# A new order of attention transposes, projections and down products in a two-layer transformer kernel

### What does this kernel compute?

```python
normed = layernorm(x) * (1 + scale) + shift          # per sequence, from cond
q, k, v = split_heads(normed @ Wqkv)
attn = softmax(mask(q @ k.T) * HD ** -0.5)           # causal in layer 0, padding in layer 1
x = x + gate * (merge(attn @ v) @ Wproj + bproj)     # the gate in layer 0 only
normed = layernorm(x) * (1 + scale2) + shift2
x = x + gate2 * (gelu(normed @ W1 + b1) @ W2 + b2)
```

### Which lines change?

The spread reciprocals move from half of `bank_o[0]` (shared with the projection) to half of `bank_o[1]` (shared with the product with the values), and the wait for the projection's reading moves from `spread_recips` to `project`. In the steps 1 to 14 the transposes of a couple come right behind the spread of the couple before, a projection comes right before the next product with the values, and down tiles 1 and 2 are no longer cut in two. VectorE and ScalarE get straight programs in place of loops, in an order for that. In step 0, `product(1)` and `product(2)` come earlier, and VectorE's and ScalarE's orders change.

```diff
-        attn_num = bank_o[1][:, 0:D]
+        attn_num, recipT = bank_o[1][:, 0:D], bank_o[1][:, D:2 * D]
...
# spread_recips
-                if n == 0:
-                    pe.wait_ge(tables_ready, 3)
-                elif t > 0:
-                    wait(pe, *proj_read(n, t))
-                else:
-                    wait(pe, *proj_read(n - 1, NT))
-                    wait(pe, gelu_done, MC * (n - 1) + 3)
...
# project
-                elif n == 0:
+                elif t == 0:
+                    wait(pe, *proj_read(n - 1, NT))
+                    wait(pe, gelu_done, MC * (n - 1) + 3)
+                else:
                     wait(pe, *proj_read(n, t))
...
# TensorE, first_attention (step 0)
                 project(0, 0, 0)
+                product(1)
                 scores(0, 0, 0, 3)
-                product(1)
                 transposes(2)
                 project(0, 0, 1)
+                product(2)
                 transposes_a(1, after_step=0)
-                product(2)
                 transposes(3)
...
# TensorE, steps 1 to 14
-                if st.mlp:
-                    down(m, lm, 0)
+                down(m, lm, 0)
                 both(probs_transposes, 1)
-                if st.mlp:
-                    down(m, lm, 1, 0, 4)
+                down(m, lm, 1)
                 pv(n, 1)
                 spread_recips(n, 1)
-                if st.mlp:
-                    down(m, lm, 1, 4, MC)
+                both(probs_transposes, 2)
+                down(m, lm, 2)
                 project(n, l, 1)
-                both(probs_transposes, 2)
-                if st.mlp:
-                    down(m, lm, 2, 0, 4)
                 pv(n, 2)
                 spread_recips(n, 2)
-                if st.mlp:
-                    down(m, lm, 2, 4, MC)
+                both(probs_transposes, 3)
+                transposes_a(st.nxt[0], after_step=n)
+                down(m, lm, 3, 0, 4)
                 project(n, l, 2)
-                for s in (6, 7):
-                    probs_transposes(n, s)
-                if st.nxt:
-                    transposes_a(st.nxt[0], after_step=n)
-                if st.mlp:
-                    down(m, lm, 3, 0, 4)
                 pv(n, 3)
                 spread_recips(n, 3)
...
# VectorE, step 0
-                divide(0, 0)
                 row_sums(0, 1)
                 recips(0, 1)
+                divide(0, 0)
...
# VectorE, steps 1 to 14, the new straight order (the loop over g is gone)
+                row_sums(n, 1)
+                recips(n, 1)
+                row_sums(n, 2)
+                recips(n, 2)
+                divide(n, 1)
+                add_down(m, lm, bm, 0)
+                tile_stats_a(n + 1, NT - 1)
+                for part in range(2):
+                    variances_a(n + 1, part)
+                row_sums(n, 3)
+                recips(n, 3)
+                add_down(m, lm, bm, 1)
+                normalise_a(n + 1, m)
+                add_projection(n, l, b, 1)
+                tile_stats_m(n, 1)
+                divide(n, 2)
+                if st.nxt[1] == 1:
+                    pad_mask(st.nxt[0], st.nxt[2])
+                modulate_a(*st.nxt, m)
+                add_projection(n, l, b, 2)
+                tile_stats_m(n, 2)
+                divide(n, 3)
+                rest(n + 1, hi_done_a, lo_done_a)
+                variances_m(n, 0)
+                add_down(m, lm, bm, 2)
+                add_projection(n, l, b, 3)
...
# ScalarE, step 0 (tables_l1 now comes ahead of read_spread(0, 0))
+                widen(0, 1)
+                read_probsT(0, 2)
+                read_probsT(0, 3)
+                read_spread(0, 1)
+                exps(0, 4)
+                exps(0, 5)
+                widen(0, 2)
+                read_probsT(0, 4)
+                read_probsT(0, 5)
+                read_spread(0, 2)
+                exps(0, 6)
+                exps(0, 7)
+                modulated_hi(1, mod_add_a, hi_done_a)
+                read_probsT(0, 6)
+                read_probsT(0, 7)
+                widen(0, 3)
+                read_spread(0, 3)
```

More of the change, by code:

```diff
@@ L226, in up_bank @@
             return bank_o[c - 2] if c in (2, 3) else bank_l[c % 2]
-        def recip_bank(n):
-            return (bank_l[0] if n == 0 else bank_o[0])[:, D:2 * D]
         def down_bank(m, t):
@@ L455, in spread_recips @@
                 wait(pe, spread_ready, NT * n + t)
-                if n == 0:
-                    pe.wait_ge(tables_ready, 3)
-                elif t > 0:
-                    wait(pe, *proj_read(n, t))
-                else:
-                    wait(pe, *proj_read(n - 1, NT))
-                    wait(pe, gelu_done, MC * (n - 1) + 3)
                 for s in range(2):
-                    mm = pe.transpose(recip_bank(n)[:, s * P:(s + 1) * P], wide[:, s * H // 2:(s + 1) * H // 2, :].rearrange("p h d -> p (h d)"), ident[:, :])
+                    mm = pe.transpose(recipT[:, s * P:(s + 1) * P], wide[:, s * H // 2:(s + 1) * H // 2, :].rearrange("p h d -> p (h d)"), ident[:, :])
                 mm.then_inc(spread_done, 1)
@@ L691, in step @@
                     return
-                if st.mlp:
-                    down(m, lm, 0)
+                down(m, lm, 0)
                 both(probs_transposes, 1)
-                if st.mlp:
-                    down(m, lm, 1, 0, 4)
+                down(m, lm, 1)
                 pv(n, 1)
                 spread_recips(n, 1)
-                if st.mlp:
-                    down(m, lm, 1, 4, MC)
+                both(probs_transposes, 2)
+                down(m, lm, 2)
                 project(n, l, 1)
-                both(probs_transposes, 2)
-                if st.mlp:
-                    down(m, lm, 2, 0, 4)
                 pv(n, 2)
                 spread_recips(n, 2)
-                if st.mlp:
-                    down(m, lm, 2, 4, MC)
+                both(probs_transposes, 3)
+                transposes_a(st.nxt[0], after_step=n)
+                down(m, lm, 3, 0, 4)
                 project(n, l, 2)
-                for s in (6, 7):
-                    probs_transposes(n, s)
-                if st.nxt:
-                    transposes_a(st.nxt[0], after_step=n)
-                if st.mlp:
-                    down(m, lm, 3, 0, 4)
                 pv(n, 3)
                 spread_recips(n, 3)
-                if st.mlp:
-                    down(m, lm, 3, 4, MC)
+                down(m, lm, 3, 4, MC)
                 project(n, l, 3)
@@ L961, in first_attention @@
                 divide(0, 1)
+                row_sums(0, 2)
+                recips(0, 2)
                 shift(0, 6)
                 shift(0, 7)
-                row_sums(0, 2)
-                recips(0, 2)
+                divide(0, 2)
                 add_projection(0, 0, 0, 1)
@@ L968, in first_attention @@
                 modulate_a(1, 0, 1)
-                divide(0, 2)
                 row_sums(0, 3)
@@ L974, in first_attention @@
                 tile_stats_m(0, 2)
+                divide(0, 3)
                 variances_m(0, 0)
-                divide(0, 3)
                 add_projection(0, 0, 0, 3)
@@ L1045, in step @@
                     return
[L1047 to L1069, removed]
                 row_sums(n, 0)
@@ L1077, in step @@
                     return
[L1078 to L1101, removed]
+                divide(n, 0)
@@ new lines, in step @@
+                shift(n, 4)
+                shift(n, 5)
+                for t in range(NT - 1):
+                    tile_stats_a(n + 1, t)
+                add_projection(n, l, b, 0)
+                tile_stats_m(n, 0)
+                shift(n, 6)
+                shift(n, 7)
+                row_sums(n, 1)
[5 more added lines that the diff above has]
+                tile_stats_a(n + 1, NT - 1)
@@ L1103, in _ @@
+                tile_stats_m(n, 2)
[4 more added lines that the diff above has]
+                add_projection(n, l, b, 3)
+                tile_stats_m(n, 3)
+                variances_m(n, 1)
+                add_down(m, lm, bm, 3)
             schedule(step)
@@ L1145, in read_spread @@
                 wait(act, attnT_ready, NT * n + t)
-                act.activation(spread[:, :, :].rearrange("p a (s q) -> p s a q", s=2), recip_bank(n).rearrange("p (s a q) -> p s a q", s=2, a=2), ACT.Copy).then_inc(spread_ready, 1)
+                act.activation(spread[:, :, :].rearrange("p a (s q) -> p s a q", s=2), recipT.rearrange("p (s a q) -> p s a q", s=2, a=2), ACT.Copy).then_inc(spread_ready, 1)
             def load_gelu():
@@ L1212, in _, with first_attention @@
             act.wait_ge(zeroed, 1)
+            def first_attention():
+                widen(0, 1)
[15 more added lines that the diff above has]
+                read_spread(0, 3)
             def last_attention(n):
@@ L1275, in step @@
                     exps(n, 3)
+                    tables_l1()
                 read_spread(n, 0)
@@ L1286, in step @@
                     exps(n, 3)
```

(23 more changed lines are left out.)

### Where does the old version spend its time?

How to read it: one execution, slowest core, us unless ns; L and a number is a source line. 1 busy time by engine, 2 the same in 40 slices (tenths; PEclk the granted TensorE clock), 3 DMA queues, 4 the chain that set the end, 5 groups by cost and what they waited for, 6 DMA issues and landing times.

```text
span 839.1 us, 19961 instructions
## 1 busy us (share of the span) xinstructions
PE 812.3 (97%) x7536; PEld 701.0 (84%) x7536; DVE 683.7 (81%) x1584; ACT 519.5 (62%) x972; POOL 398.0 (47%) x432
## 2 busy tenths in 40 slices
PE   8969999999999999999898999999999999999998
PEld 7857888889888898888787879898888989888877
DVE  6787798888979888897888968888787888878851
ACT  3545847476584847648475484756748475674843
POOL 4522927548283663828548291432616143261605
PEclk9979999999999999999999999999999999999999
DMA  9401031030303003030220301001010100100000
GB/s 305 135 1 51 2 100 40 2 101 2 101 2 77 26 2 101 2 101 2 70 62 2 105 1 54 2 3 54 1 55 1 54 3 2 54 2 26 2 26 26
DMA packets 32974, 36.86 MB, mean 44 GB/s; under 512 B 2224, under 2 KB 30640, under 8 KB 32880
## 3 DMA queue, kind: packets, MB, share of 16 engines
q1 hardware_dynamic: 32880, 35.60, 14.4%
HBM read 27.08 MB, written 8.52 MB: 42 GB/s over the span
## 4 chain that ended last, share of the span: by engine, by line
PE 74%; DVE 11%; ACT 7%; issue 5%; POOL 2%; DMA 1%; SPq 0%; ACTq 0%; DVEq 0%; POOLq 0%
PE bank_l L541 18%; PE bank_l L377 8%; PE bank_t L377 7%; PE bank_o L488 6%; PE bank_s L377 5%; PE bank_s L436 5%; PE bank_t L449 5%; PE bank_o L477 5%; PE bank_o L377 4%; PE bank_o L464 3%; ACT hid_full L1156 3%; DVE row_max L842 2%; PE bank_l L515 2%; PE bank_s L431 2%; PE bank_s L363 2%
## 5 line engine op out<-in xcount | busy, mean ns | idle before, releaser
L1375 POOL TENSOR_TENSOR hid_lo<-hid_full,hid_hi 128x512 fp32r<-128x512 f32 x126 | 160.2, 1301 | 82.6 <-ACT hid_hi L1168 82.6
L541 PE MATMUL bank_l<-w_hi,hid_hi 128*128 128x256 f32 x464 | 137.7, 297 | 0.0
L541 PE MATMUL bank_l<-w_lo,hid_hi 128*128 128x256 f32 x464 | 128.6, 277 | 0.0
L541 PE MATMUL bank_l<-w_hi,hid_lo 128*128 128x256 f32 x464 | 128.6, 277 | 0.0
L1131 ACT ACTIVATE probs<-probs 128x512 f32<-128x512 f32 x128 | 75.6, 626 | 48.6 <-DVE probs L845 48.4
L842 DVE TENSOR_REDUCE row_max<-bank_s 128x8 f32<-128x512 f32 x128 | 87.6, 684 | 10.4 <-PE bank_s L436 9.0
L1136 ACT ACTIVATE probsT<-bank_t 128x512 f32<-128x512 f32 x128 | 69.6, 599 | 42.1 <-PE bank_t L449 42.0
L845 DVE TENSOR_TENSOR probs<-bank_s,row_max 128x512 f32<-128x512 f32 x128 | 88.5, 691 | 4.4
L541 PEld LDWEIGHTS bank_l<-w_hi,hid_hi 128*128 128x128 f32 x464 | 87.3, 188 | 1.8
L541 PEld LDWEIGHTS bank_l<-w_lo,hid_hi 128*128 128x128 f32 x464 | 87.7, 189 | 0.0
L541 PEld LDWEIGHTS bank_l<-w_hi,hid_lo 128*128 128x128 f32 x464 | 87.1, 188 | 0.0
(11 more groups left out here) (160 smaller groups left out, 2066.6 us busy)
## 6 DMA issues: line engine op xcount, KB each, us to landing
x_in<-in_x SPq DMA_DIRECT2D x8, 512.0 KB, 6.5
gate_a<-gate_table SPq DMA_DIRECT2D x16, 256.0 KB, 4.1
gate_m<-gate_table SPq DMA_DIRECT2D x16, 256.0 KB, 5.0
between_layers<-x_attn SPq DMA_DIRECT2D x8, 512.0 KB, 5.8
x_in<-between_layers SPq DMA_DIRECT2D x8, 512.0 KB, 5.4
out<-x_attn SPq DMA_DIRECT2D x7, 512.0 KB, 3.2
stage<-in_w SPq DMA_DIRECT2D x2, 1024.0 KB, 10.6
early<-in_wada SPq DMA_DIRECT2D x1, 1024.0 KB, 8.3
```

The source lines that it names most:

```text
L541: mm = pe.matmul(bank[:, 0:D], hid[x][:, c, t * P:(t + 1) * P], w2[w][:, c, :], start=(c == x == w == 0), stop=(c == MC - 1 and x == 1))
L1375: pool.tensor_tensor(hid[1][:, c, :], hid_full[:, c % 4, :], hid[0][:, c, :].bitcast(F32), ALU.subtract).then_inc(hid_lo_done, 1)
```

### What were the times without the change?

| what | value |
|---|---|
| time, median of 3 runs | 841.9 us (841.29 to 843.06) |
| the profiled execution | 841.36 us, its span 839.1 us |
| TensorE busy | 812.3 us (97%), granted clock 0.994 in the mean |
| VectorE busy | 683.7 us (81%) |
| ScalarE busy | 519.5 us (62%) |
| GpSimd busy | 398.0 us (47%) |
| TensorE waiting at the scores' mask (L431) for VectorE's `probs` | 4.5 us in 2 waits |
| TensorE waiting at the projection (L488) for `attnT` | 1.9 us in 4 waits |

### What did the forecast say?

The prediction took TensorE, 97% busy, to bound the kernel where the change acts, with VectorE busy in step 0. It summed 841.9 - 6 + 8 - 4 = 840 us, range 836.0 to 844.5.

### Faster or slower?

Slower: a run takes 0.53% more time than it did.

The changed kernel takes 844.76 us (median of 9 runs, 844.19 to 847.71) against 841.35 us for the kernel before in the same comparison; the ratio is 1.0053 with a 95% interval of 1.0036 to 1.0070. It is slower, by 3.4 us by medians and by 4.5 us by the ratio (which puts it at 845.8 us). The profiled execution's span is 842.5 us (839.1 before); TensorE's busy time is the same, 812.5 us (812.3 before), so the difference is time in which TensorE stands still.

What follows compares the result with a forecast made beforehand.

Steps and rivals of the forecast that it cites:

- three terms: Whole kernel: 6 us saved by fewer switches and earlier normalisation, 8 us added by a new wait, 4 us gained in step 0.
- The wait was foreseen: Down tile 2, 14 steps: waits for VectorE's reading of tile 0 behind couple 1's divide; 0.6 us a step, 8 us.
- Four fewer switches: TensorE, 14 steps: fewer changes between plain fp32 work and split products, some 0.1 us each, save 0.3 to 0.4 us a step.
- the earlier normalisation: 14 steps: perhaps 0.1 us a step, within about 0.45 us a step saved together with the fewer switches.
- the two waits named for it: Step 0, TensorE: a product's 2.8 us wait for ScalarE's copy of transposed probabilities, and the wait before the last scores; 4 us counted.
- The other side that the prediction had: Down tile 2 waits reach 0.8 us, step 0 gives only 1 us: 846 us; chance of slower 0.25.

### Why was the prediction wrong?

The forecast was 840.0 us, faster, from three terms; the time is 844.76 us, slower, and just above the range's end at 844.5.

**The main cause is a new wait of 0.64 us in each of 14 steps, 9.0 us.** Down tile 2 overwrites the PSUM bank of tile 0 and must wait until VectorE has read it. That reading stands behind the divide of couple 1, whose spread the change moved to just one set of transposes ahead of down tile 2. With only these two VectorE operations exchanged, the span fell from 842.5 to 835.5 us, below the 839.1 us of the kernel before (ratio to it 0.9938, 0.9905 to 0.9971). The Trainium skill, "PSUM — Partial Sum Buffer", section "PSUM bank collisions raise a hardware error", has the rule that PSUM is to be guarded by semaphores, by bank and quadrant. The trace agrees that TensorE holds off: the row of the reading ends at 198.41 us (198.00 + 0.41), and the first product of tile 2 starts at 198.47.

**The wait was foreseen, and its size held.** The prediction put it at 1.6 us of chain less 1.0 us of TensorE work, 0.6 us a step and 8 us in all; measured were 1.71 us from the spread's transposes to down tile 2 (196.76 to 198.47) less 1.07 us, 0.64 us. Only in layer 1 does it show in full: there the steps 10 to 14 are 0.68 to 0.78 us longer each than before; in layer 0 the steps 2 to 6 are 0.24 to 0.29 us longer.

**The step that failed is the saving set against it.** "Four fewer switches" were to give 0.3 to 0.4 us a step, and the earlier normalisation 0.1 us, 6 us in all. The edges of the down products did save 0.28 us. But the count took the new joins for free: a spread followed by transposes takes 0.27 to 0.28 us where it took 0.20 us before down products, and a projection followed by a product with the values 0.95 us where it took 0.87 us before transposes. Two of each cost 0.33 us, so the merge loses 0.05 us a step. With the wait taken away the steps of layer 1 took 49.00 to 49.02 us against 48.98 us before, so the merge gives nothing back. The timeline before already had a spread followed by transposes, in step 0 (40.63 to 40.90 us, 0.27), and the prediction did not read it.

**The earlier normalisation gave about its sum, in layer 0 alone.** In the steps 1 to 6 TensorE no longer waits for the normalised input (in step 3 before, its weight load stood 0.2 us for it), which gives 0.18 us each (1.85 to 1.67 us from the transposes of couple 3 to down tile 3), and nothing in layer 1, where there was no such wait; 0.1 us in each of 14 steps was forecast. Another 0.2 us or so, which the prediction did not have, went in layer 0 at the projection of couple 2: before the change it began at 206.03 us, behind its divide at 205.55, and from the half of down tile 2 ahead of it to the piece behind it was 2.49 us (204.51 to 207.00) against 2.31 us in layer 1 (655.62 to 657.93). Steps 1 to 14 together cost 7.8 us (1.7 in steps 1 to 6, without the lower clock of step 1; 2.6 in steps 7 to 9; 3.5 in steps 10 to 14), where 2 us were forecast. By the losses elsewhere (an estimate: 0.3 us for step 7, 0.7 us each for steps 8 and 9) 1.7 of the 2.6 us are to be expected; the rest lies within the 2.7 us by which steps 7 and 8 together differ between runs with the same program there.

**Step 0 gave the forecast amount, in part by luck.** 4 us were predicted. The traces show 5.0 us less 0.95 us of lower clock in step 1; the new step 0 alone made the kernel 3.3 us faster (ratio 0.9961, 0.9934 to 0.9988). Taking it back out of the changed kernel made the span 2.7 us longer; the ratios (1.0064 against 1.0053) differ by 0.9 us, less than their intervals. One of the two waits named for it did go: the one before the last scores fell from 2.87 to 0.50 us. TensorE's clock, granted at 0.72 from 44 to 50 us before, stayed at 1.00 there, which the prediction did not count. The other wait only moved: the third product with the values waited 2.81 us for ScalarE's copy and now waits 1.45 us, but the fourth waits 3.17 us where it waited 0.41 us. ScalarE makes that copy at 55.16 us, behind the rounding of the next step's input at 54.02 us, which waited for VectorE.

In sum: -4.0 for step 0, +7.8 for the steps, -0.3 at the end, +3.5 us; the spans differ by 3.4 us. The other side that the prediction had, 846 us, is nearer to the time, but it came to that by a wait of 0.8 us and a step 0 worth only 1 us, and neither was so.

What stays open: why a spread before transposes and a projection before the small products take 0.08 us longer each, and why steps 7 and 8, with the loads for layer 1, differ by up to 2.7 us in sum between runs whose other steps agree.

### What carries over to other kernels?

When pieces of work are put together on a full engine, the buffers that the next piece overwrites come due earlier: for each of them, look where the reader stands in the other engine's order, and put the reading ahead of work that it does not need. One exchanged pair on VectorE took 7.0 us off the span, where the whole rearrangement had added 3.4 us. A saved switch is a saving only if the new neighbours follow each other as quickly, and rows for those pairs may already stand elsewhere in the same trace.

### What did the runs show that was not expected?

- A shorter step 0 took a stretch of lower clock into the next step. In the kernel before, TensorE also stood still for 2.81 us late in step 0 and was granted 0.52 from 56.0 to 62.0 us, but it was back at full clock when step 1 began (1.00 from 65.5 to 68.0 us). In the changed kernel it stood still for 3.17 us ahead of the last product with the values, was granted 0.50 (1.2 GHz of 2.4) from 56.0 to 60.5 us and 0.59 from 60.5 to 63.0 us, and 0.95 us of the 5.0 us went there. With the new step 0 alone, step 1 lost 1.9 us in the profiled execution. The Trainium skill, "TensorE: Matmul & The Clock Gate", section "HAM oscillation — how this bites in real kernels", tells of matmuls that start at the lower clock behind a wait for a transfer. The windows agree, with a wait for ScalarE in place of a transfer.
- Orders of two engines are worth little apart: VectorE's new order under TensorE's old one had 28.4 us of waits at the projection, in 25 places, and was 3.8% slower than the kernel before.
- A wait that is taken away can come back in part: with down tile 0 read ahead of the divide, only 0.26 of the 0.64 us were won in layer 0, since the last projection then had to wait for the divide of couple 3.
